# Three two-input VectorE operations of a graph kernel's first walk, with one input moved from SBUF to a PSUM bank

## The chip, the core and the metric

The kernel runs on one NeuronCore of a Trainium2 chip. Its engines are TensorE (PE in the profile: matrix products, results into PSUM), VectorE (DVE), ScalarE (ACT), GpSimd (POOL) and SyncE (SP, which here only issues DMAs). Every engine works through its own list of instructions in order; engines wait for each other through semaphores. The metric is the device time of one execution, in microseconds (us). Before the change it is 4217.95 us, the median of three runs that lie between 4216.07 and 4218.65.

## The reference

The computation is two graph layers over 12500 nodes of 128 features and 200000 edges, sorted by their destination node `dst`. The edges' source nodes `src` are in no order. For the first walk, this matters:

```python
h = relu(x @ W_ft + b_ft)
pos = h[:, :3]
dpos = pos[src] - pos[dst]                 # one row per edge
dist = norm(dpos); dist_norm = dist / max(dist)
transformed = h[src] @ W_conv + b_conv
# four views: weights from dist and dpos, summed per dst, normalised, two small layers
...
# second layer: sums over the same edges, but grouped by src
w = edge_weight / deg[src]
out = segment_sum(w[:, None] * h1[dst], src)
```

So the first walk over the edges has two tasks: to fetch the row of every edge's source node and measure its distance to the destination, and to sort the edges (index and weight) by their source node for the second layer.

## The kernel before, in words

An early stage writes `node_table`, a row of 132 values for each node. The first walk then goes over 157 spans of 1280 edges, each span as ten tiles of 128 edges (one edge in each partition, `SPT` = 10). In each span:

- **GpSimd** (`gather`, line 896) fetches source rows from `node_table`: one indirect DMA for each of six or seven of the ten tiles. The row numbers come from SBUF (`w_at_src`). The other three or four tiles, the late ones, get their positions through TensorE instead. GpSimd also writes sorted records back (`scatter`, line 909), one indirect DMA for every pair of spans in the first 96 spans (paired spans) and one for every span in the last 61 (single spans).
- **ScalarE** turns indices into selection matrices (`find_slots`, `find_late`), stages the row numbers of the next span (`stage_index`, line 930, after a wait for the gathers of the span before), and casts the bucket marks (`cast_hot`).
- **TensorE** (`body`, in this order): counts earlier edges of the same bucket (`count_earlier`, into the PSUM tile `w_pf`), multiplies marks by records (`record`, lines 1070), spreads indices, picks destination positions (`pick_positions`, `w_pd`) and late source positions (`pick_late`, `w_pg`).
- **VectorE** (`body`, in this order): `split_window`; `measure` of the span before, which first waits for `w_pg`; `rank`; `mark` for the span after; `place`.

The change touches `mark` and `rank`. `mark` makes the bucket marks `w_hot`: 10 tiles by 49 buckets, 1 where a tile's edge falls in a bucket (line 1192). TensorE's counts turn them into each edge's slot number. `rank` reduces the counts to `w_slot_no` (line 1242), makes the slot marks `w_slot_hot` of 10 by 56 (line 1245), and multiplies them by the edge's record of two numbers (line 1251, two instructions, into `w_vals`). All of lines 1192, 1245 and 1251 are TENSOR_TENSOR instructions whose two inputs both lie in SBUF. After a result that the next instruction needs, VectorE waits on a semaphore of its own (`Chain.link`).

GpSimd's gather of span q waits for the staged row numbers, for the store of the rows that lie in its buffer, and for `measure` of span q - 2 (two buffers).

Of the kernel before, what the change touches and what calls it, by code (L numbers as in the profile page):

```python
# [116 lines left out]
def resnorm_gnn(nc, x, src, dst, edge_weight, W_ft, b_ft, W_conv, b_conv, velocity_factor,  # L117
# [52 lines left out]
    with top:  # L170
# [528 lines left out]
        with nc.If(is_sorted()):  # L699

            with ExitStack() as ctx:
# [45 lines left out]
                slot_hot = tensor(ctx, "w_slot_hot", [P, SPT, CELL])  # L747
# [8 lines left out]
                pf = bank(ctx, "w_pf", [P, SPT, NB])  # L756
# [3 lines left out]
                 picked, grid_picked, masked_ready, measured, measure_step, hot_ready, hot_cast,  # L760
                 prefixed, ranked_ready, rank_step, vals_ready, recorded, taken, cell_ready,
# [5 lines left out]
                        "masked_ready", "measured", "measure_step", "hot_ready", "hot_cast", "prefixed",  # L767
# [255 lines left out]
                def _(pe):  # L1023
# [22 lines left out]
                    def count_earlier(q):  # L1046

                        pe.wait_ge(hot_ready, q.n + 1)
                        after(pe, ranked_ready, q.n)
                        nc.tensor.matmul(pf[:, :, :], before_b[:, :], hot[q.h][:, :, :],  # L1050
                                         start=True, stop=False, skip_group_check=True)
# [76 lines left out]
                def _(dve):  # L1128
# [58 lines left out]
                    def mark(q):  # L1187
                        if outside(q):
                            return
                        after(dve, prefixed, q.n - 1)  # L1190
                        after(dve, hot_cast, q.n - 1)
                        nc.vector.tensor_tensor(
                            hot[q.h][:, :, :], hi_iota[:, :].unsqueeze(1).to_broadcast([P, SPT, NB]),
                            bucket[:, tiles(q)].unsqueeze(2).to_broadcast([P, SPT, NB]),
                            ALU.is_equal).then_inc(hot_ready, 1)
# [42 lines left out]
                    def rank(q):  # L1238

                        dve.wait_ge(prefixed, q.n + 1)  # L1240
                        chain = Chain(dve, rank_step, q.n)
                        nc.vector.tensor_reduce(slot_no[:, tiles(q)], pf[:, :, :], axis=AX.X,
                                                op=ALU.max).then_inc(ranked_ready, 1)
                        dve.wait_ge(ranked_ready, q.n + 1)
                        chain.link(nc.vector.tensor_tensor(
                            slot_hot[:, :, :],
                            cell_iota[:, :].unsqueeze(1).to_broadcast([P, SPT, CELL]),
                            slot_no[:, tiles(q)].unsqueeze(2).to_broadcast([P, SPT, CELL]), ALU.is_equal))
                        after(dve, recorded, q.n - 1)
                        for w in range(2):  # L1250
                            last = nc.vector.tensor_tensor(
                                vals[q.h][:, w, :, :], slot_hot[:, :, :],
                                pair[:, w, tiles(q)].unsqueeze(2).to_broadcast([P, SPT, CELL]),
                                ALU.mult)
                        last.then_inc(vals_ready, 1)
# [1915 lines left out]
```

## Time and profile before

| | before |
|---|---|
| median of three runs | 4217.95 us (4216.07 to 4218.65) |
| span of the profiled execution | 4231.4 us |
| busy over the whole span | PE 79%, DVE 73%, ACT 67%, POOL 68% |
| first walk, first and last gather start | 139.6 and 1631.4 us |
| gathers of the first walk (line 896) | 1021, mean 1018 ns |
| scatters of the first walk (line 909) | 109 |

The profile gives the span of one execution, from its first to its last instruction, and no separate time of that execution for what lies around it. The span alone is 13.4 us (0.3%) longer than the median of the timed runs. Busy shares over the whole span are averages over stages with different limits; the rows further down are therefore cut to the first walk. Register, branch and semaphore instructions and the issue of DMAs by SP and ACT do not count as busy. For POOL, a gather's row is the time in which GpSimd prepares the transfer.

### The profile page before, as it was taken

Reading aid. Unit: us, or ns where it says so; the run is one execution under the profiler, and the core shown is the slowest. Engines: PE = TensorE matmul, PEld = TensorE weight load, DVE = VectorE, ACT = ScalarE, POOL = GpSimd, SP = SyncE. Lnnn points to the kernel's source line nnn. Section 1 sums busy time; section 2 is a strip of 40 time slices with the busy share of each in tenths; the row PEclk is TensorE's granted clock in tenths of the full one; section 3 lists DMA queues with packets and bytes.
Section 4 is the critical chain, followed back from the end, with each engine's and each line's share of the span. In section 5 each row is a group of like instructions: output and inputs, shape, how many; then the busy total and the mean of one; then the engine's idle time right before and its main releaser. Section 6 shows DMA issues by size and latency. Waiting matters only on the chain. (4 is left out here: it accounts for less than half of the span.)

```text
span 4231.4 us, 113593 instructions
## 1 busy us (share of the span) xinstructions
PE 3339.0 (79%) x30222; PEld 3086.3 (73%) x30222; DVE 3104.4 (73%) x9431; ACT 2820.5 (67%) x6760; POOL 2866.4 (68%) x2930
## 2 busy tenths in 40 slices
PE   6478777777767773588888825886899999999998
PEld 4367666666666662488888724775899999999998
DVE  2777777777777777888888875665677777777776
ACT  3477777777777774466666612443777877777786
POOL 3577777777777773477777710575777777777775
PEclk9688988889888886799999968998999999999999
DMA  5344444444343442477777794675333333333332
GB/s 157 90 115 118 115 118 115 118 114 121 108 109 109 111 111 53 113 197 197 192 199 195 196 268 129 204 224 170 80 74 76 75 74 73 74 73 76 76 73 55
DMA packets 592006, 522.81 MB, mean 124 GB/s; under 512 B 329973, under 2 KB 485697, under 8 KB 591911
## 3 DMA queue, kind: packets, MB, share of 16 engines
q1 hardware_dynamic: 454310, 291.51, 24.8%
q0 software_dynamic: 94192, 195.52, 20.3%
q10 hardware_dynamic: 43409, 34.66, 2.6%
q8 instruction: 41, 0.67, 0.1%
q14 instruction: 54, 0.44, 0.0%
HBM read 343.60 MB, written 177.79 MB: 123 GB/s over the span
## 5 line engine op out<-in xcount | busy, mean ns | idle before, releaser
L896 POOL DMA_INDIRECT w_src_row<-node_table,w_at_src x1021 | 1039.5, 1018 | 318.6 <-issue 274.5
L2530 POOL DMA_INDIRECT edge_room<-h_table,g_at_dst x980 | 937.8, 957 | 312.1 <-issue 268.4
L1663 PE MATMUL w_pw<-w_weighed,w_row_in 128*128 128x224 f32 x3140 | 629.6, 359 | 202.6 <-ACT w_weighed L1630 106.0
L1663 PEld LDWEIGHTS w_pw<-w_weighed,w_row_in 128*128 128x128 f32 x3140 | 592.3, 192 | 239.8 <-DMA w_row_in<-node_table,w_at_late 117.9
L1676 POOL DMA_INDIRECT w_row_in<-node_table,w_at_late x549 | 558.2, 1017 | 215.2 <-issue 149.3
L2661 PE MATMUL g_ps<-edge_room,g_same 128*128 128x129 f32 x3920 | 481.4, 278 | 0.0
L1630 ACT ACTIVATE w_weighed<-w_put,aberr_room 128x56 f32<-128x56 f32 x1570 | 398.4, 329 | 106.8 <-DVE w_put L1594 105.6
L2661 PEld LDWEIGHTS g_ps<-edge_room,g_same 128*128 128x128 f32 x3920 | 454.2, 192 | 0.0
L2761 DVE TENSOR_TENSOR g_pick<-g_sp,g_node_f 128x1024 bf16<-128x1024 f32 x196 | 239.6, 1222 | 260.8 <-PE g_sp L2625 237.7
L2749 DVE TENSOR_SCALAR g_same<-g_iota_f,g_lo,g_record 128x256 f32<-128x256 f32 x1176 | 409.9, 416 | 8.1 <-DVE g_lo L2739 8.1
L2673 PE MATMUL g_ps<-edge_room,g_win_same 128*128 128x129 f32 x3136 | 394.6, 279 | 10.8 <-ACT edge_room L2582 10.8
L1601 DVE TENSOR_TENSOR w_weighed<-w_put,aberr_room 128x280 f32<-128x280 f32 x942 | 368.9, 447 | 41.3
L2094 POOL DMA_INDIRECT early_room<-h_low,pre_at x196 | 188.0, 959 | 278.1 <-DMA h_low<-h 218.7
L2673 PEld LDWEIGHTS g_ps<-edge_room,g_win_same 128*128 128x128 f32 x3136 | 367.3, 192 | 11.0 <-issue 11.0
L952 ACT ACTIVATE w_apart<-w_pr,w_neg_p 56x512 bf16<-56x512 f32 (+1 forms) x471 | 287.9, 611 | 103.1 <-PE w_pr L1030 77.9
L1210 DVE SCALAR_TENSOR_TENSOR w_masked<-w_tile_start,w_late_hi,w_pg 128x147 f32<-128x147 f32 x549 | 175.5, 365 | 245.5 <-PE w_pg L1096 240.0
L1083 PE MATMUL w_pd<-w_win_parts,w_pick 56*128 56x9 bf16 x1570 | 64.3, 165 | 360.6 <-ACT w_pick L956 355.5
L2547 ACT ACTIVATE src_lo<-g_iota_f,g_neg_lo 128x256 bf16<-128x256 f32 x784 | 334.0, 500 | 12.7 <-DVE g_in_win L2722 12.7
L2556 ACT ACTIVATE g_win_same<-src_hi,g_win_record 128x256 f32<-128x256 bf16 x784 | 334.2, 496 | 11.9 <-ACT src_hi L2551 4.5
L1083 PEld LDWEIGHTS w_pd<-w_win_parts,w_pick 56*128 56x128 bf16 x1570 | 50.4, 96 | 386.1 <-ACT w_pick L956 386.1
L2639 PE MATMUL g_pw<-g_held_part,g_pick 128*128 128x128 bf16 x4704 | 296.6, 220 | 38.4 <-DVE g_pick L2761 28.6
L1096 PE MATMUL w_pg<-w_grid_parts,w_pick_lo 128*128 128x147 bf16 x3294 | 326.6, 273 | 0.0
(323 smaller groups left out, 7037.1 us busy)
## 6 DMA issues: line engine op xcount, KB each, us to landing
gathered<-w_src_row SPq DMA_DIRECT2D x79, 462.0 KB
w_row_in<-gathered SPq DMA_DIRECT2D x79, 462.0 KB
aggT<-w_total SPq DMA_DIRECT2D x157, 224.0 KB
gathered<-w_src_row SPq DMA_DIRECT2D x78, 396.0 KB
w_row_in<-gathered SPq DMA_DIRECT2D x78, 396.0 KB
aggT<-w_zeros ACTq DMA_DIRECT2D x157, 159.5 KB
a_in<-aggT SPq DMA_DIRECT2D x50, 500.0 KB
a_again<-aggT SPq DMA_DIRECT2D x24, 1024.0 KB, 6.3
```

What stands on the lines that cost most here:

```text
L896: pool.indirect_dma_start(src_row[q.h][:, k, :], None, node_table, bass.IndirectOffsetOnAxis(ap=at_src[q.h][:, k:k + 1], axis=0),).then_in ...
L1096: last = nc.tensor.matmul(pg[a // 2][:, a % 2, :, :].rearrange("p c t -> p (c t)"), pick_lo[:, at:at + P], grid_parts[:, j, i, :, :].rearr ...
L1601: last = nc.vector.tensor_tensor(weighed[b % 4][:, :, v, :], put[b % 4][:, :, :], aberr[:, v, here].unsqueeze(2).to_broadcast([P, TPU, WIN ...
L1630: last = nc.scalar.activation(weighed[b % 4][:, k, v, :], put[b % 4][:, k, :], ACT.Copy, scale=aberr[:, v, bass.ds(u * TPU + k, 1)])
L1663: last = nc.tensor.matmul(pw[b % 4][:, :, :], row_in[s][:, b % 2 * TPU + k, 0:F], weighed[b % 4][:, k, :, :], start=(k == 0), stop=(k == T ...
L1676: pool.indirect_dma_start(row_in[s][:, 2 * TPU - LATES[s % 2] + a, :], None, node_table, bass.IndirectOffsetOnAxis(ap=at_late[s][:, a:a + ...
L2530: pool.indirect_dma_start(h_row[r][:, j, 0:F], None, h1_table, bass.IndirectOffsetOnAxis(ap=at_dst[r][:, j:j + 1], axis=0),).then_inc(rows ...
L2547: last = nc.scalar.activation(apart[:, j, :], iota_f[:, :], ACT.Abs, bias=neg_lo[q.h][:, r * PW + j:r * PW + j + 1])
L2556: last = nc.scalar.activation(win_same[e][:, j, :], equal[:, j, :], ACT.Copy, scale=win_record[q.h][:, r * PW + j, 1:2])
L2661: last = nc.tensor.matmul(ps[q.h][t][:, :], same[r][:, j, t * P:(t + 1) * P], rows_of(q, r, j), start=(r == 0 and j == 0), stop=False, ski ...
L2673: last = nc.tensor.matmul(ps[q.h][t][:, :], win_same[e][:, j, t * P:(t + 1) * P], win_row[e][:, j, :], start=False, stop=(r == PARTS - 1 a ...
L2749: last = nc.vector.tensor_scalar(same[r][:, j, :], iota_f[:, :], lo[r][:, j:j + 1], record[r][:, j, 1:2], ALU.is_equal, ALU.mult)
```

## The change

`w_pf`, the PSUM tile of the counts (490 of a bank's 512 values), becomes one view of a whole bank, `w_count_room`. The same bank now also holds, at other times, the slot marks (`slot_hot`, for five tiles at a time, 280 values, over the place of the counts), the ten slot numbers (`slot_here`) and the ten bucket numbers (`bucket_here`) at its end. The bucket numbers and the slot numbers are copied there by an added small TENSOR_SCALAR each. Each of the marks and products then has one input in PSUM and one in SBUF. The slot marks and products, one and two instructions of 560 elements before, become two and four instructions of 280. `count_earlier` may now overwrite the bank only after the products (`vals_ready`), where it waited for the reduction (`ranked_ready`).

```diff
-                slot_hot = tensor(ctx, "w_slot_hot", [P, SPT, CELL])
...
-                pf = bank(ctx, "w_pf", [P, SPT, NB])
+                count_room = bank(ctx, "w_count_room", [P, 4 * P])
+                pf = count_room[:, 0:SPT * NB].rearrange("p (k b) -> p k b", k=SPT)
+                slot_hot = count_room[:, 0:TPU * CELL].rearrange("p (k c) -> p k c", k=TPU)
+                slot_here, bucket_here = (count_room[:, at:at + SPT]
+                                          for at in (4 * P - 2 * SPT, 4 * P - SPT))
...
                     def count_earlier(q):
                         pe.wait_ge(hot_ready, q.n + 1)
-                        after(pe, ranked_ready, q.n)
+                        after(pe, vals_ready, q.n)
...
                     def mark(q):
-                        after(dve, prefixed, q.n - 1)
+                        after(dve, prefixed, q.n)
+                        nc.vector.tensor_scalar(bucket_here, bucket[:, tiles(q)], 0.0, None, ALU.add)\
+                            .then_inc(bucket_held, 1)
+                        dve.wait_ge(bucket_held, q.n + 1)
                         after(dve, hot_cast, q.n - 1)
                         nc.vector.tensor_tensor(
                             hot[q.h][:, :, :], hi_iota[:, :].unsqueeze(1).to_broadcast([P, SPT, NB]),
-                            bucket[:, tiles(q)].unsqueeze(2).to_broadcast([P, SPT, NB]),
+                            bucket_here.unsqueeze(2).to_broadcast([P, SPT, NB]),
                             ALU.is_equal).then_inc(hot_ready, 1)
...
                     def rank(q):
-                        chain.link(nc.vector.tensor_tensor(
-                            slot_hot[:, :, :],
-                            cell_iota[:, :].unsqueeze(1).to_broadcast([P, SPT, CELL]),
-                            slot_no[:, tiles(q)].unsqueeze(2).to_broadcast([P, SPT, CELL]), ALU.is_equal))
-                        after(dve, recorded, q.n - 1)
-                        for w in range(2):
-                            last = nc.vector.tensor_tensor(
-                                vals[q.h][:, w, :, :], slot_hot[:, :, :],
-                                pair[:, w, tiles(q)].unsqueeze(2).to_broadcast([P, SPT, CELL]),
-                                ALU.mult)
+                        chain.link(nc.vector.tensor_scalar(slot_here, slot_no[:, tiles(q)], 0.0, None, ALU.add))
+                        for i in range(2):
+                            half = slice(i * TPU, (i + 1) * TPU)
+                            chain.link(nc.vector.tensor_tensor(
+                                slot_hot, cell_iota[:, :].unsqueeze(1).to_broadcast([P, TPU, CELL]),
+                                slot_here[:, half].unsqueeze(2).to_broadcast([P, TPU, CELL]),
+                                ALU.is_equal))
+                            if i == 0:
+                                after(dve, recorded, q.n - 1)
+                            for w in range(2):
+                                last = nc.vector.tensor_tensor(
+                                    vals[q.h][:, w, half, :], slot_hot,
+                                    pair[:, w, bass.ds(q.chunk * SPT + i * TPU, TPU)].unsqueeze(2)
+                                    .to_broadcast([P, TPU, CELL]), ALU.mult)
+                            if i == 0:
+                                chain.link(last)
```

On VectorE, from the end of one span's `measure` to the start of the next `split_window`, this stands before (`w_pf` is the tile of the counts, and the last number of a row the elements in each partition):

```order
L1235 TENSOR_REDUCE edge_room<-w_dpos 128x10
L1242 TENSOR_REDUCE w_slot_no<-w_pf 128x10
L1245 TENSOR_TENSOR w_slot_hot<-w_cell_iota,w_slot_no 128x560
L1251 TENSOR_TENSOR w_vals<-w_slot_hot,w_pair 128x560 x2
L1192 TENSOR_TENSOR w_hot<-w_hi_iota,w_bucket 128x490
L1176 CAST w_win_parts<-w_pos_win 56x2x3
```

At the same place of VectorE's list this stands after the change (`w_count_room` is the PSUM bank, whichever part of it is read or written):

```order
L1242 TENSOR_REDUCE edge_room<-w_dpos 128x10
L1249 TENSOR_REDUCE w_slot_no<-w_count_room 128x10
L1252 TENSOR_SCALAR w_count_room<-w_slot_no 128x10
L1255 TENSOR_TENSOR w_count_room<-w_cell_iota,w_count_room 128x280
L1262 TENSOR_TENSOR w_vals<-w_count_room,w_pair 128x280 x2
L1255 TENSOR_TENSOR w_count_room<-w_cell_iota,w_count_room 128x280
L1262 TENSOR_TENSOR w_vals<-w_count_room,w_pair 128x280 x2
L1195 TENSOR_SCALAR w_count_room<-w_bucket 128x10
L1199 TENSOR_TENSOR w_hot<-w_hi_iota,w_count_room 128x490
L1180 CAST w_win_parts<-w_pos_win 56x2x3
```

Five instructions became ten. Nothing moved past anything else, and the lists of the other engines hold the same instructions as before.

## Rows read from the trace of the kernel before

**Rows 1.** Paired, single spans: us; PE, PEld, DVE, ACT, POOL busy (x); clock, DMA, GB/s.
```profile
255.00:1033.00 778.00, 602.91 (x6262) 528.96 (x6263) 585.49 (x1766) 594.96 (x1307) 596.38 (x592) 0.89 0.42 116
...
1033.00:1600.00 567.00, 411.14 (x4315) 358.52 (x4314) 410.95 (x1305) 418.92 (x981) 435.28 (x433) 0.85 0.40 110
```

**Rows 2.** Groups of instructions, POOL, first walk: xcount | busy us, mean ns.
```profile
L896 POOL DMA_INDIRECT w_src_row<-node_table,w_at_src x984 | 999.1, 1015 | 300.1 <-issue 264.5 <-DVE w_at_cell L1269 19.8 <-DMA gathered<-w_src_row 5.8
...
L909 POOL DMA_INDIRECT sorted_table<-w_rec_sb,w_at_cell x108 | 103.3, 956 | 38.2 <-issue 33.7 <-DVE w_at_cell L1269 2.5 <-DMA sorted_table<-w_rec_sb,w_at_cell 2.0
```

**Rows 3.** Lines 896 and 909 alone: shortest/median/longest ns, first and last start.
```profile
L896 POOL DMA_INDIRECT w_src_row<-node_table,w_at_src x1021: 940/947/1837, 139.6 to 1631.4; - x171
...
L909 POOL DMA_INDIRECT sorted_table<-w_rec_sb,w_at_cell x109: 898/917/1396, 187.6 to 1639.0; - x109
```

**Rows 4.** Timeline, single spans: start us, us, engine, line, operation.
```profile
1301.48 0.67 DVE L1242 TENSOR_REDUCE w_slot_no<-w_pf 128x490 f32 x1
...
1302.18 0.74 DVE L1245 TENSOR_TENSOR w_slot_hot<-w_cell_iota,w_slot_no 128x560 f32<-128x560 f32 x1
...
1303.04 1.39 DVE L1251 TENSOR_TENSOR w_vals<-w_slot_hot,w_pair 128x560 f32<-128x560 f32 x2
1303.09 1.53 POOL L896 DMA_INDIRECT w_src_row<-node_table,w_at_src  x1 [0.30 <-issue]
...
1304.36 0.66 DVE L1192 TENSOR_TENSOR w_hot<-w_hi_iota,w_bucket 128x490 bf16<-128x490 bf16 x1
1304.93 0.94 POOL L896 DMA_INDIRECT w_src_row<-node_table,w_at_src  x1 [0.30 <-issue]
```

**Rows 5.** Timeline, the last walk.
```profile
3300.81 1.23 DVE L2761 TENSOR_TENSOR g_pick<-g_sp,g_node_f 128x1024 bf16<-128x1024 f32 x1 [0.97 <-PE g_sp L2625]
...
3301.24 0.94 POOL L2530 DMA_INDIRECT edge_room<-h_table,g_at_dst  x1 [0.30 <-issue]
```

**Rows 6.** The page's groups, last walk: gathers and marks.
```profile
L2530 POOL DMA_INDIRECT edge_room<-h_table,g_at_dst x980 | 937.8, 957 | 312.1 <-issue 268.4
...
L2761 DVE TENSOR_TENSOR g_pick<-g_sp,g_node_f 128x1024 bf16<-128x1024 f32 x196 | 239.6, 1222 | 260.8 <-PE g_sp L2625 237.7
```

**Rows 7.** Groups of POOL, paired spans only (255 to 1033 us).
```profile
L896 POOL DMA_INDIRECT w_src_row<-node_table,w_at_src x550 | 557.0, 1013 | 167.8 <-issue 150.7 <-DVE w_at_cell L1269 8.5 <-DVE edge_room L1235 3.4
L909 POOL DMA_INDIRECT sorted_table<-w_rec_sb,w_at_cell x42 | 41.6, 990 | 14.1 <-issue 14.1
```

**Rows 8.** Groups of POOL, single spans only (1033 to 1600 us).
```profile
L896 POOL DMA_INDIRECT w_src_row<-node_table,w_at_src x376 | 382.8, 1018 | 114.6 <-issue 97.9 <-DVE w_at_cell L1269 10.1 <-DMA gathered<-w_src_row 2.7
L909 POOL DMA_INDIRECT sorted_table<-w_rec_sb,w_at_cell x57 | 53.2, 934 | 17.4 <-issue 17.4
```

**Rows 9.** DVE's waits and marks, paired spans (255 to 1033 us).
```profile
L1210 DVE SCALAR_TENSOR_TENSOR w_masked<-w_tile_start,w_late_hi,w_pg 128x147 f32<-128x147 f32 x294 | 94.4, 365 | 124.9 <-PE w_pg L1096 120.9
...
L1192 DVE TENSOR_TENSOR w_hot<-w_hi_iota,w_bucket 128x490 bf16<-128x490 bf16 x84 | 55.6, 662 | 0.0
```

**Rows 10.** DVE's waits, single spans (1033 to 1600 us).
```profile
L1210 DVE SCALAR_TENSOR_TENSOR w_masked<-w_tile_start,w_late_hi,w_pg 128x147 f32<-128x147 f32 x202 | 64.1, 365 | 98.9 <-PE w_pg L1096 98.5
```

**Rows 11.** Timeline, DVE: a chain of small operations, then three masks.
```profile
1318.17 0.17 DVE L1178 CAST w_win_parts<-w_win_rest 56x6 bf16<-56x6 f32 x1
1318.37 0.16 DVE L1179 TENSOR_TENSOR w_win_parts<-w_win_rest,w_win_parts 56x6 bf16<-56x6 f32 x1
1318.48 0.92 DVE L1210 SCALAR_TENSOR_TENSOR w_masked<-w_tile_start,w_late_hi,w_pg 128x147 f32<-128x147 f32 x3
```

**Rows 12.** Groups of DVE, first walk: a reduction from PSUM and one from SBUF.
```profile
L1242 DVE TENSOR_REDUCE w_slot_no<-w_pf 128x490 f32 x142 | 94.9, 668 | 9.3 <-issue 5.1 <-PE w_pf L1054 1.5
...
L1224 DVE TENSOR_REDUCE w_late_pos<-w_masked 128x9 f32<-128x441 f32 x76 | 45.8, 603 | 0.0
```

**Rows 13.** Waits of PE and ACT, paired spans.
```profile
PE w_pd L1083 <- ACT w_pick L956: 175.9, 85, 4.8
...
ACT w_at_src L930 <- DMA w_src_row<-node_table,w_at_src: 102.9, 58, 4.5
```

More of the change, by code:

```diff
@@ L755, in resnorm_gnn @@
                 pd = bank(ctx, "w_pd", [P, 2, TPU, 9])
-                pf = bank(ctx, "w_pf", [P, SPT, NB])
+                count_room = bank(ctx, "w_count_room", [P, 4 * P])
[3 more added lines that the diff above has]
+                                          for at in (4 * P - 2 * SPT, 4 * P - SPT))
+                assert SPT * NB + 2 * SPT <= 4 * P and TPU * CELL <= SPT * NB
                 rec = bank(ctx, "w_rec", [P, 2, CELL])
@@ L759, in resnorm_gnn @@
                  slots_ready, late_staged, grid_split, win_split, split_step, spread, seen, pick_ready,
-                 picked, grid_picked, masked_ready, measured, measure_step, hot_ready, hot_cast,
-                 prefixed, ranked_ready, rank_step, vals_ready, recorded, taken, cell_ready,
+                 picked, grid_picked, masked_ready, measured, measure_step, bucket_held, hot_ready,
+                 hot_cast, prefixed, ranked_ready, rank_step, vals_ready, recorded, taken, cell_ready,
                  run_ready, end_step, place_found) = (
@@ L766, in resnorm_gnn @@
                         "split_step", "spread", "seen", "pick_ready", "picked", "grid_picked",
-                        "masked_ready", "measured", "measure_step", "hot_ready", "hot_cast", "prefixed",
+                        "masked_ready", "measured", "measure_step", "bucket_held", "hot_ready", "hot_cast", "prefixed",
                         "ranked_ready", "rank_step", "vals_ready", "recorded", "taken",
@@ L1048, in count_earlier @@
                         pe.wait_ge(hot_ready, q.n + 1)
-                        after(pe, ranked_ready, q.n)
-                        nc.tensor.matmul(pf[:, :, :], before_b[:, :], hot[q.h][:, :, :],
+                        after(pe, vals_ready, q.n)
+                        nc.tensor.matmul(pf, before_b[:, :], hot[q.h][:, :, :],
                                          start=True, stop=False, skip_group_check=True)
@@ L1240, in rank @@
                         dve.wait_ge(prefixed, q.n + 1)
-                        chain = Chain(dve, rank_step, q.n)
-                        nc.vector.tensor_reduce(slot_no[:, tiles(q)], pf[:, :, :], axis=AX.X,
+                        chain = Chain(dve, rank_step, 4 * q.n)
+                        nc.vector.tensor_reduce(slot_no[:, tiles(q)], pf, axis=AX.X,
                                                 op=ALU.max).then_inc(ranked_ready, 1)
                         dve.wait_ge(ranked_ready, q.n + 1)
-                        chain.link(nc.vector.tensor_tensor(
-                            slot_hot[:, :, :],
-                            cell_iota[:, :].unsqueeze(1).to_broadcast([P, SPT, CELL]),
-                            slot_no[:, tiles(q)].unsqueeze(2).to_broadcast([P, SPT, CELL]), ALU.is_equal))
-                        after(dve, recorded, q.n - 1)
-                        for w in range(2):
-                            last = nc.vector.tensor_tensor(
-                                vals[q.h][:, w, :, :], slot_hot[:, :, :],
-                                pair[:, w, tiles(q)].unsqueeze(2).to_broadcast([P, SPT, CELL]),
-                                ALU.mult)
+                        chain.link(nc.vector.tensor_scalar(slot_here, slot_no[:, tiles(q)], 0.0, None, ALU.add))
[14 more added lines that the diff above has]
+                                chain.link(last)
                         last.then_inc(vals_ready, 1)
```

## The prediction

> **What bounds the kernel now.** I cut the trace to the first walk, since nothing else changes. The busy time by stage comes first: in 778 us of paired spans and 567 us of single spans no engine is over 77% busy, and POOL has 596.4 us of 778 and 435.3 of 567 [rows 1]. Busy time alone names no bound here. POOL's groups do. In the paired spans, 550 gathers and 42 scatters hold 557.0 + 41.6 us, and the idle time ahead of them, 167.8 + 14.1 us, is 0.31 us for each; together 780.5 us, the whole window [rows 7]. In the single spans the same sum is 382.8 + 53.2 + 114.6 + 17.4 = 568.0 us of 567 [rows 8]. The idle time is "issue" nearly throughout, a fixed 0.30 us between two transfers. So POOL goes from one indirect DMA straight to the next and waits for nobody: it is the bound. The other engines wait for it in the end. DVE waits 124.9 us for `w_pg` over 84 paired spans, 1.49 us a span, and 98.9 us over 58 single spans, 1.71 a span [rows 9, 10]; ACT waits 102.9 us in the paired window for rows that the gathers bring [rows 13].
>
> A span takes 778/84 = 9.26 us paired and 567/58 = 9.78 us single. The counts come from the masks, three or four in turn in a span: 294/3.5 = 84 and 202/3.5 = 58 [rows 1, 9, 10].
>
> **Why a gather isn't always 0.94 us.** Over the walk the mean gather is 1015 ns, but the median of this line is 947 and the shortest 940; for the scatter 956 against 917 [rows 2, 3]. Most are at the floor and some are much longer. The timeline shows which: the gather at 1303.09 starts 0.05 us after the two products of line 1251 and takes 1.53 us; the next, at 1304.93, starts as the marks of line 1192 end and takes 0.94 [rows 4]. Reading through the walk like this, gathers that overlap lines 1192, 1245 or 1251 carry the excess. The last walk has the counterpart: there the long TENSOR_TENSOR (line 2761, 1222 ns) has one input in PSUM (`g_sp`) and one in SBUF, and the gather that starts at 3301.24 us, while it runs, takes 0.94 [rows 5]; 980 gathers of that walk have a mean of 957 ns [rows 6]. The changed operations have exactly this kind of inputs, so I expect their gathers to fall to about 947.
>
> The Trainium skill (SBUF — State Buffer, "Who interferes with whom") says that a DVE instruction with two SBUF inputs contends with a GpSimd instruction that reads SBUF, but also that `tensor_tensor` was seen not to stall DMAs, since preparing descriptors needs the write side (its authors call this inferred). By the second half the change would free nothing. The trace sides with the first half: 1.53 us beside a TENSOR_TENSOR with two SBUF inputs, 0.94 beside one with a PSUM input.
>
> **The gain on POOL.** Gathers: 984 x (1015 - 947) ns = 67 us. Scatters: 108 x (956 - 917) ns = 4 us [rows 2, 3]. Sum 71 us. As periods: paired (550 x 1.252 + 42 x 1.222)/84 = 8.81 us a span, with 0.947 + 0.305 for a gather and 0.917 + 0.305 for a scatter, against 9.26; single (376 x 1.252 + 57 x 1.222)/58 = 9.32 against 9.78 [rows 3, 7, 8]. That is 96 x 0.45 + 61 x 0.46 = 71 us again. Bounds: nothing (the stretch stays) and some 75 us (shortest instead of median).
>
> **The cost on DVE.** All new work is on DVE, between `measure` and `split_window`, and none of it lies beside other DVE work. From start to start of the timeline, a step is elements/0.96 ns plus a fixed part: 0.70 us after the reduction of 490 (0.51 + 0.19), 0.86 after the marks of 560 (0.58 + 0.28; two waits follow), 1.32 for the two products of 560 (2 x 0.58 + 0.15) [rows 4]; a chained operation of 6 elements takes a step of 0.20 [rows 11]. I work with these.
> - Copy of the slot numbers, 10 elements, chained: +0.20.
> - Slot marks in halves: 0.29 + 0.28 and 0.29 + 0.19 = 1.05 against 0.86: +0.19.
> - Products in halves: 0.29 + 0.07, 0.29 + 0.19, then 0.29 + 0.07 twice = 1.56 against 1.32: +0.24. The 0.07 is the spacing of two products with no wait between them, half of 0.15.
> - Copy of the bucket numbers, followed by two waits: +0.29. The marks themselves (490 elements) stay.
>
> Sum +0.92 us a span. Price of PSUM as an input: the reduction of 490 from PSUM takes 668 ns, 158 beyond its elements, that of 441 from SBUF 603 ns, 144 beyond [rows 12]: 14 ns, taken as nothing; likewise line 2761 has 1222 - 1067 = 155 ns beyond its 1024 elements [rows 6]. As the upper bound I take the three masks of 147 elements, which read PSUM and follow each other without a wait: 0.92 us in all with 0.365 for one, so (0.92 - 0.365)/2 = 0.28 apart, 0.13 beyond the elements instead of 0.07 [rows 9, 11], +0.06 for each. No row shows DVE writing to PSUM. From below it could save up to the 0.14 us of a fixed part in each of the four such instructions; from above it may cost the same 0.06 again. I take zero, since reads differ by 14 ns.
>
> A sentence on the page: the Trainium skill (VectorE: DVE Perf Modes, "The TRN2 errata") gives 58 cycles fixed for SBUF sources and 120 for PSUM sources, an estimate of 65 ns more for each of seven instructions, 0.45 us a span. The two reductions show 14 ns and don't bear it out.
>
> **Does DVE still fit?** DVE's need is the period less its wait: 9.26 - 1.49 + 0.92 = 8.69 us paired, against POOL's 8.81; single 9.78 - 1.71 + 0.92 = 8.99 against 9.32 [rows 9, 10]. So the cover is 1.49 us and nearly all of it goes: 0.92 to the new work and 0.45 to the shorter period, with 0.12 left. That cannot be used in full, because the loads alternate: spans with six gathers, light for POOL, have four late tiles, heavy for DVE (line 1210 has three or four masks). Two buffers let POOL run ahead by about a span. For paired spans I take 8.95 us, for single ones 9.36.
>
> What waits behind DVE's longer chain: the count of the next span needs `w_hot`, the record product needs `w_vals`, both on PE. PE has 2.07 us a span of waiting for ACT ahead of `w_pd` (175.9/85) [rows 13]; this hides 0.92 us of later marks. The new wait of `count_earlier` for `vals_ready` costs nothing, since it waits for `w_hot` anyway, which DVE makes after the products. `mark`'s wait for `prefixed` was passed by `rank` just before.
>
> **Sum.** Paired 96 x (9.26 - 8.95) = 30 us, single 61 x (9.78 - 9.36) = 26 us: 56 us. The profiled span is 4231.4 us, so it would become 4175; against the median of the timed runs 4217.95 - 56 = 4162 us.
>
> **Rivals.**
> - *POOL stays the only bound.* DVE's last 0.12 us is enough, since POOL's stalls now average out over two buffers. Gain 71 us, 4147 us. For it: the need is below POOL's in both stages. Against it: 0.12 us is 1.4% of a span, with alternating loads.
> - *DVE becomes the bound in the paired spans.* With +0.06 for each of the seven instructions that read PSUM, +0.42: 9.11 us paired, 9.41 single. Gain 96 x 0.15 + 61 x 0.37 = 37 us, 4181 us. For it: the spacing of the masks; against it the reductions. The skill's fixed cycles, above, would give nearly this.
> - *DVE slower than POOL ever was.* On top of 0.42, each of the five new waits costs another 0.10, as the step after line 1245 is 0.09 longer than that after line 1242 [rows 4]: in all 0.92 + 0.42 + 0.50 = 1.84 us. Paired 7.77 + 1.84 = 9.61, single 8.07 + 1.84 = 9.91: 96 x 0.35 + 61 x 0.13 = 42 us lost, 4260 us. It decides from about +1.6 us a span on, where paired spans lose as much as single ones gain. Against it: chained small operations step by 0.20 with their waits in [rows 11].
> - *The stretch stays.* If gathers are held by VectorE's writes or by any long VectorE operation, POOL keeps 9.26 and 9.78 and DVE's cover takes the 0.92: 4218 us. Against it: rows 5.
>
> **How the numbers follow.** The forecast (gain 45 to 65 us) has 0.50, POOL alone 0.20, DVE binding (gain 9 to 45) 0.17, DVE slower 0.08, no change 0.05. About 0.2% (8.4 us) is what a measurement tells from no change. Faster 0.87, same 0.05, slower 0.08. For 8 in 10 I leave out the slower case and most of no change: the range goes from 4143, the full gain with the shortest transfers, to 4205, a gain of 13.
>
> **What would show it.** Right: gathers of line 896 with a mean near 950 to 960 ns, DVE's wait for `w_pg` down to 0.2 to 0.4 us a span, spans of 8.95 and 9.36 us, POOL's idle time beyond 0.30 ended now and then by `measure` or the staged index. Wrong: gathers still at 1015 ns (the cause of the stretch), or new TENSOR_SCALAR and half-size steps well above 0.20 and 0.48 us (DVE's price), or PE's `w_pg` arriving later, with POOL waiting for DVE throughout.

## The result and the profile after

The changed kernel takes 4180.16 us (median of four runs, 4177.61 to 4184.93), the kernel before in the same measurement 4218.3 us. The ratio is 0.9908, with a 95% interval of 0.9894 to 0.9922: 33 to 45 us gained, 38 in the medians. The forecast was 4162 us, with a range of 4143 to 4205.

Lines 900 and 913 of the changed kernel are lines 896 and 909 of before. This view gives shortest/median/longest ns and the first and last start, and answers to [rows 3]:

```profile
L900 POOL DMA_INDIRECT w_src_row<-node_table,w_at_src x1021: 938/944/1839, 140.7 to 1580.6; - x171
...
L913 POOL DMA_INDIRECT sorted_table<-w_rec_sb,w_at_cell x109: 895/915/1007, 188.3 to 1589.8; - x109
```

The last gather starts at 1580.6 us instead of 1631.4. The median hardly moved; what went is the tail. The groups of POOL (xcount | busy us, mean ns | idle before, and what ended it) show it in the mean, first over the paired spans (255 to 1005 us), which answer to [rows 7]:

```profile
L900 POOL DMA_INDIRECT w_src_row<-node_table,w_at_src x543 | 513.5, 946 | 168.8 <-issue 154.8 <-DVE edge_room L1242 9.4 <-DMA gathered<-w_src_row 2.4
L913 POOL DMA_INDIRECT sorted_table<-w_rec_sb,w_at_cell x42 | 41.4, 986 | 27.0 <-issue 27.0
```

The mean gather fell from 1013 to 946 ns. But the 42 scatters now have 27.0 us of idle time ahead of them, 0.64 us each, where they had 14.1. That is the one new thing on POOL. In DVE's groups of the paired spans the wait for `w_pg` is less than a third of what it was, 38.5 us where [rows 9] has 124.9:

```profile
L1217 DVE SCALAR_TENSOR_TENSOR w_masked<-w_tile_start,w_late_hi,w_pg 128x147 f32<-128x147 f32 x290 | 90.5, 364 | 38.5 <-PE w_pg L1100 37.2 <-issue 0.7
```

The timeline (start us, us, engine, line, operation), DVE and POOL, in a paired span, answers to [rows 4]:

```profile
650.75 0.67 DVE L1249 TENSOR_REDUCE w_slot_no<-w_count_room 128x490 f32 x1
...
651.46 0.17 DVE L1252 TENSOR_SCALAR w_count_room<-w_slot_no 128x10 f32 x1
651.66 0.45 DVE L1255 TENSOR_TENSOR w_count_room<-w_cell_iota,w_count_room 128x280 f32<-128x280 f32 x1
...
652.24 0.81 DVE L1262 TENSOR_TENSOR w_vals<-w_count_room,w_pair 128x280 f32<-128x280 f32 x2
...
652.38 0.94 POOL L900 DMA_INDIRECT w_src_row<-node_table,w_at_src  x1 [0.30 <-issue]
...
653.08 0.46 DVE L1255 TENSOR_TENSOR w_count_room<-w_cell_iota,w_count_room 128x280 f32<-128x280 f32 x1
653.62 0.94 POOL L900 DMA_INDIRECT w_src_row<-node_table,w_at_src  x1 [0.30 <-issue]
653.68 0.81 DVE L1262 TENSOR_TENSOR w_vals<-w_count_room,w_pair 128x280 f32<-128x280 f32 x2
...
654.40 0.16 DVE L1195 TENSOR_SCALAR w_count_room<-w_bucket 128x10 f32 x1
654.60 0.67 DVE L1199 TENSOR_TENSOR w_hot<-w_hi_iota,w_count_room 128x490 bf16<-128x490 bf16 x1
...
654.87 0.94 POOL L900 DMA_INDIRECT w_src_row<-node_table,w_at_src  x1 [0.30 <-issue]
655.18 0.15 DVE L1279 TENSOR_TENSOR w_place_at<-w_reached,w_start 128x1 f32 x1
655.37 0.15 DVE L1282 TENSOR_SCALAR w_at_cell<-w_place_at 128x1 int32<-128x1 f32 x1
...
656.54 0.98 POOL L913 DMA_INDIRECT sorted_table<-w_rec_sb,w_at_cell  x1 [0.73 <-issue]
```

Three things are to be seen. The gather at 652.38 starts while the products run and that at 654.87 while the marks run; both take 0.94 us, where one that starts with the products in [rows 4] has 1.53. The stretch from the start of the reduction to the start of `place` is 655.18 - 650.75 = 4.43 us. Before, it was 1304.93 - 1301.48 = 3.45 (`place` started there together with the gather of the last of [rows 4]): DVE's work grew by 0.98 us a span. And the scatter at 656.54 sat idle for 0.73 instead of 0.30 us; its addresses (`w_at_cell`) were finished at 655.52, 1.02 us earlier. The view names "issue". But of the 20 scatters between 200 and 1560 us that sat idle for more than 0.36 us, 19 start 0.95 to 1.02 us after the end of their addresses, and no scatter in this stretch starts sooner after them: they wait for `place`.

**A bookkeeping for all kernels.** POOL's first walk is 1021 gathers with a fixed pause, so two numbers describe a kernel: the mean gather (page, whole walk), and the idle time above the usual 0.305 us, summed over all pauses longer than 0.36 us of the timeline and divided by the spans. Periods run from mark to mark (`w_hot`): 92 paired spans, 60 single ones. Each row is one profiled execution; the times are those of the timed runs. The kernel before was profiled twice.

| kernel | mean gather, ns | period paired / single, us | long idle paired / single, us a span | DVE's wait for w_pg, us a span | time, us |
|---|---|---|---|---|---|
| before, first profile | 1018 | 9.23 / 9.77 | 0.02 / 0.00 | 1.43 / 1.72 | 4218.3 |
| before, second profile | 1010 | 9.18 / 9.70 | 0.01 / 0.00 | 1.39 / 1.69 | 4225.6 |
| changed | 949 | 8.97 / 9.35 | 0.21 / 0.02 | 0.45 / 0.53 | 4180.2 |
| sbuf_twin | 1025 | 9.27 / 9.88 | 0.02 / 0.02 | 0.77 / 1.04 | 4237.2 |
| marks_only | 999 | 9.09 / 9.68 | 0.02 / 0.00 | 1.19 / 1.63 | 4211.3 |
| rank_only | 961 | 8.98 / 9.45 | 0.14 / 0.02 | 0.57 / 0.82 | 4183.8 |
| place_early | 949 | 8.91 / 9.36 | 0.14 / 0.03 | 0.44 / 0.49 | 4174.9 |
| after_more | 949 | 9.05 / 9.37 | 0.28 / 0.06 | 0.29 / 0.27 | 4187.9 |
| whole | 949 | 8.86 / 9.33 | 0.09 / 0.03 | 1.01 / 1.34 | 4166.8 |
| whole_place | 949 | 8.86 / 9.30 | 0.08 / 0.01 | 1.14 / 1.27 | 4168.0 |
| whole_twin | 1003 | 9.16 / 9.68 | 0.02 / 0.02 | 1.20 / 1.67 | 4217.9 |
| both_walks | 949 | 8.86 / 9.30 | 0.09 / 0.00 | 1.02 / 1.30 | 4126.7 |

The time follows from the two POOL columns, if the second profile of before is the base. Changed kernel: 1021 x (1010 - 949) ns = 62 us freed, 96 x 0.21 + 61 x 0.02 = 21 us given back, 41 us net; measured 38. With the first profile as base it would be 49.

### The profile page after: what moved, and what is told of

It reads as the page before. It is cut to its first block and busy times, and to the rows that moved or that the text cites. A ratio compares the mean times of both kernels' runs of the same rounds, so it can differ in the third digit from the quotient of the medians.

```text
span 4183.3 us, 115292 instructions
## 1 busy us (share of the span) xinstructions
PE 3333.1 (80%) x30222; PEld 3071.3 (73%) x30222; DVE 3200.5 (77%) x10216; ACT 2819.8 (67%) x6760; POOL 2790.1 (67%) x2930
## 5 line engine op out<-in xcount | busy, mean ns | idle before, releaser
L900 POOL DMA_INDIRECT w_src_row<-node_table,w_at_src x1021 | 968.6, 949 | 324.9 <-issue 285.2
L1689 POOL DMA_INDIRECT w_row_in<-node_table,w_at_late x549 | 558.7, 1018 | 215.2 <-issue 149.3
L960 ACT ACTIVATE w_pick<-w_apart,w_one_c 56x512 bf16<-56x512 bf16 (+1 forms) x471 | 306.2, 650 | 15.3
L1100 PE MATMUL w_pg<-w_grid_parts,w_pick_lo 128*128 128x147 bf16 x3294 | 316.4, 267 | 0.0
L2652 PEld LDWEIGHTS g_pw<-g_held_part,g_pick 128*128 128x128 bf16 x4704 | 277.4, 98 | 47.9 <-DVE g_pick L2774 35.9
```

Of the source, the lines that this page charges most:

```text
L900: pool.indirect_dma_start(src_row[q.h][:, k, :], None, node_table, bass.IndirectOffsetOnAxis(ap=at_src[q.h][:, k:k + 1], axis=0),).then_in ...
L1689: pool.indirect_dma_start(row_in[s][:, 2 * TPU - LATES[s % 2] + a, :], None, node_table, bass.IndirectOffsetOnAxis(ap=at_late[s][:, a:a + ...
L2652: last = nc.tensor.matmul(pw[e][:, j, :], pick[e][:, j, i, :], held_part[k][:, r * PW + j, i, :], start=(i == 0 and k == 0), stop=(i == BL ...
```

## The experiments

The ratios below are to the kernel before, which ran beside them in each of three groups of measurements (15 timed runs in each, medians 4220.7, 4223.1 and 4220.3 us, all between 4213.4 and 4229.2). The first group has `sbuf_twin`, `whole`, `marks_only` and `rank_only`, the second `place_early`, `whole_place`, `after_more` and `before_again`, the third `whole_twin` and `both_walks`.

### Is it the port? The same instructions with both inputs in SBUF

`sbuf_twin` is the changed kernel with the three helpers in SBUF:

```diff
-                slot_hot = count_room[:, 0:TPU * CELL].rearrange("p (k c) -> p k c", k=TPU)
-                slot_here, bucket_here = (count_room[:, at:at + SPT]
+                marks_room = tensor(ctx, "w_marks_room", [P, 4 * P])
+                slot_hot = marks_room[:, 0:TPU * CELL].rearrange("p (k c) -> p k c", k=TPU)
+                slot_here, bucket_here = (marks_room[:, at:at + SPT]
```

> The changed kernel, with slot marks, slot numbers and bucket numbers in one SBUF tensor instead of the PSUM bank; the same ten VectorE instructions. Theory (gathers are held while VectorE reads two SBUF tensors; the change works by the PSUM input): the gathers of the first walk are back at about 1015 ns, spans at 9.26 and 9.78 us, 4218 us (4210 to 4230), since VectorE's extra 0.87 us a span fits into its 1.49 us of waiting. Rival (the shorter operations, 280 elements instead of 560, free GpSimd): gathers stay near 950 ns, about 4180 us.

It takes 4237.15 us, ratio 1.0038 (1.0024 to 1.0052). The theory's direction holds, and the rival of the shorter operations falls: the page has a mean gather of 1025 ns.

```profile
L901 POOL DMA_INDIRECT w_src_row<-node_table,w_at_src x1021 | 1046.5, 1025 | 319.6 <-issue 284.7
```

Its timeline shows a gather that starts after the products (they end at 703.65) and 0.05 us after the marks, and is held by the marks alone:

```profile
702.84 0.81 DVE L1263 TENSOR_TENSOR w_vals<-w_marks_room,w_pair 128x280 f32<-128x280 f32 x2
...
703.76 0.67 DVE L1200 TENSOR_TENSOR w_hot<-w_hi_iota,w_marks_room 128x490 bf16<-128x490 bf16 x1
703.81 1.44 POOL L901 DMA_INDIRECT w_src_row<-node_table,w_at_src  x1 [0.30 <-issue]
```

With only the place of the helpers changed, 4237.2 - 4180.2 = 57 us lie between the two kernels. The size missed: I expected no change against before, and it is 16 us slower. Its mean gather is 15 ns over the second profile of before, 15 us over 1021 gathers, and DVE still waited 0.77 and 1.04 us a span. So the new instructions did not cost by being DVE's bound. Where the 15 us come from can be counted, by what VectorE runs at the moment in which a gather starts. In the second profile of before, 234 gathers start inside slot marks or products and take 63 us more than 944 ns each, and 1 starts inside the marks. In `sbuf_twin` 286 start inside slot marks or products, which are half as long and hold them for 41 us, and 79 inside the marks, nearly all within 0.12 us of their start, for 36 us: 77 us against 63. The instructions are no worse in themselves; the gathers meet them at other moments.

### Without the cuts: `whole`, `whole_twin`

`whole` needs no halves. The slot marks stay in SBUF; of each product the other input, the record's numbers, is copied to PSUM. The small copies have no wait of their own behind them (what waits behind the first of them is the wait for the reduction), and the reduction writes the slot numbers straight into the bank (`hold` copies the bucket numbers of the next span):

```diff
-                        nc.vector.tensor_reduce(slot_no[:, tiles(q)], pf, axis=AX.X,
-                                                op=ALU.max).then_inc(ranked_ready, 1)
+                        nc.vector.tensor_reduce(slot_here, pf, axis=AX.X, op=ALU.max)\
+                            .then_inc(ranked_ready, 1)
+                        hold(q.back(-1))
                         dve.wait_ge(ranked_ready, q.n + 1)
+                        nc.vector.tensor_scalar(pair_here, pair[:, :, tiles(q)], 0.0, None, ALU.add)...
+                        nc.vector.tensor_scalar(slot_no[:, tiles(q)], slot_here, 0.0, None, ALU.add)...
+                        nc.vector.tensor_tensor(slot_hot[:, :, :], cell_iota..., slot_here..., ALU.is_equal)...
+                        dve.wait_ge(rank_step, 3 * q.n + 3)
...
+                                vals[q.h][:, w, :, :], slot_hot[:, :, :],
+                                pair_here[:, w, :].unsqueeze(2).to_broadcast([P, SPT, CELL]),
```

> Marks and products uncut (560 elements), slot marks in SBUF again; instead the slot numbers, the bucket numbers and the record's numbers are copied into the PSUM bank by small instructions with no wait behind them, so that every long operation still has one PSUM input. VectorE is about 0.6 us a span shorter than in the changed kernel. Theory (VectorE's longer chain costs the paired spans 0.2 us each, because POOL now and then waits for it): paired spans fall from 8.97 to about 8.8 us, single ones stay at 9.38; 4163 us (4158 to 4170), gathers at 946 ns. Rival (the rest is POOL's own time, or TensorE and ScalarE): 4180 us as the changed kernel.

4166.78 us, ratio 0.9874 (0.9859 to 0.9890); 4163 was expected. Its DVE timeline:

```profile
530.14 0.67 DVE L1252 TENSOR_REDUCE w_count_room<-w_count_room 128x10 f32<-128x490 f32 x1
530.72 0.16 DVE L1195 TENSOR_SCALAR w_count_room<-w_bucket 128x10 f32 x1
530.95 0.18 DVE L1256 TENSOR_SCALAR w_count_room<-w_pair 128x20 f32 x1
531.07 0.17 DVE L1258 TENSOR_SCALAR w_slot_no<-w_count_room 128x10 f32 x1
531.15 0.73 DVE L1260 TENSOR_TENSOR w_slot_hot<-w_cell_iota,w_count_room 128x560 f32<-128x560 f32 x1
531.91 1.38 DVE L1268 TENSOR_TENSOR w_vals<-w_slot_hot,w_count_room 128x560 f32<-128x560 f32 x2
533.22 0.66 DVE L1203 TENSOR_TENSOR w_hot<-w_hi_iota,w_count_room 128x490 bf16<-128x490 bf16 x1
```

From the reduction to the end of the marks' step (the next instruction starts at 533.79) it is 3.65 us, against 4.43 in the changed kernel and 3.45 before. The two copies without a wait behind them step by 0.12 and 0.08 us where the chained ones take 0.20; the first, with the wait for the reduction behind it, takes 0.23. DVE's wait is back at about 1.0 us a span, POOL's long idle fell from 0.21 to 0.09. In the bookkeeping: 62 - (96 x 0.09 + 61 x 0.03) = 52 us; measured 54.

In the changed kernel the products' PSUM input is their first, in `whole` their second; both have the same mean gather of 949 ns.

`whole_twin` is `whole` with the copies going to SBUF:

```diff
-                pair_here = count_room[:, 0:2 * SPT].rearrange("p (w k) -> p w k", w=2)
+                marks_room = tensor(ctx, "w_marks_room", [P, 4 * P])
+                pair_here = marks_room[:, 0:2 * SPT].rearrange("p (w k) -> p w k", w=2)
```

> The kernel with uncut operations (whole), with the three small copies going to an SBUF tensor instead of the PSUM bank: the same instructions, but every long operation has two SBUF inputs again. Theory (the port alone): gathers at 1006 to 1014 ns as in the kernel before, spans of 9.2 and 9.7 us, 4221 us (4215 to 4228); the 14 us that sbuf_twin was slower than that came from its cut operations. Rival (small copies with no wait hold GpSimd too, or the order of the instructions matters): 4235 us or more, or under 4200 us.

4217.91 us, ratio 0.9992 (0.9983 to 1.0001), gathers of 1003 ns. So the copies alone do nothing that can be told from no change, and the PSUM place of 10 + 10 + 20 numbers is worth 4217.9 - 4166.8 = 51 us, instruction for instruction (50 us if each is taken against the kernel before of its own group). This is the cleanest proof of the cause.

### The parts: `marks_only`, `rank_only`

`marks_only` has the changed `mark` and the `rank` of before; `rank_only` the changed `rank` and the `mark` of before.

> Only the bucket marks have their second input in PSUM; rank is as before. Theory: of the excess of the gathers the marks carry about 0.3 (their overlaps with gathers, 26 of 87 us), so the mean gather falls from 1015 to about 995 ns and the time by 22 us to 4196 us. Rival (marks are 2-byte tensors and hold nobody): gathers at 1015 ns, 4218 us.

4211.28 us, ratio 0.9979 (0.9970 to 0.9988): 9 us gained instead of 22. The mean gather is 999 ns.

> Only slot marks and products use PSUM; the bucket marks are as before. Theory: 0.7 of the excess goes, mean gather about 967 ns, 50 us gained on POOL less a few us that POOL waits for VectorE's longer chain: 4174 us (4168 to 4182), so about as fast as the changed kernel. Rival (the marks' share is the larger one): gathers above 990 ns, 4195 us or more.

4183.77 us, ratio 0.9913 (0.9898 to 0.9928), mean gather 961 ns. I had given the marks 0.3 of the excess, by how long they and gathers overlap. Against the second profile of before (1010 ns) the parts are 11 ns and 49 ns, together 60 of 61. That they add up doesn't show two separate holds: before the change hardly a gather starts inside the marks, and in `marks_only` it is the slot marks and products that hold for less, 51 us instead of 63, as gathers meet them at other moments.

The hold by the marks is seen in `rank_only`, where they alone still read two SBUF tensors. 61 gathers start inside them and take 13 us more than 944 ns each, which is the 12 ns between the means of `rank_only` and of the changed kernel. Another 123 start earlier and still run when the marks begin; none of these takes more than 0.95 us. One of each kind:

```profile
358.39 0.66 DVE L1196 TENSOR_TENSOR w_hot<-w_hi_iota,w_bucket 128x490 bf16<-128x490 bf16 x1
358.44 1.43 POOL L900 DMA_INDIRECT w_src_row<-node_table,w_at_src  x1 [0.30 <-issue]
...
382.71 0.94 POOL L900 DMA_INDIRECT w_src_row<-node_table,w_at_src  x1 [0.30 <-issue]
383.13 0.66 DVE L1196 TENSOR_TENSOR w_hot<-w_hi_iota,w_bucket 128x490 bf16<-128x490 bf16 x1
```

So a two-byte TENSOR_TENSOR does hold gathers, against the rival, and what counts isn't overlap but the start. A gather that starts 0.05 us after the marks takes 1.43 us, at 0.25 us 1.22, at 0.49 us 0.99: 0.94 us plus what is left of the marks, less 0.12. The same sum, with slot marks and products treated alike, comes within 0.04 us of 1005 to 1015 of the 1021 gathers in each of six profiles (both of before, `sbuf_twin`, `marks_only`, `rank_only`, `whole_twin`). Length of overlap, from which I had the 0.3, was the wrong measure.

### Where POOL waits now: `place_early`, `whole_place`

The place where `place` stands in VectorE's body:

```diff
                         measure(q.back(1))
+                        place(q.back(2))
                         if not outside(q):
                             rank(q)
                         mark(q.back(-1))
-                        place(q.back(2))
```

> The changed kernel with place, the step that gives the scatter its addresses, moved on VectorE ahead of rank and mark (it stood behind them). Theory (POOL's long idle times in the changed kernel, 20 us between 200 and 1560 us, most of them ahead of every second scatter, are waits for place at the end of VectorE's longer chain): they go, spans of 8.85 us paired, 9.40 single, about 4168 us (4163 to 4174). Rival (VectorE's whole work is the bound of the paired spans, wherever place stands): 4180 us, with the idle time now ahead of gathers.

4174.93 us, ratio 0.9888 (0.9873 to 0.9903): 5 us under the changed kernel instead of 12. The two stand in different groups, and against the kernel before of each it would be 10 us; the first walks of the two profiles, from first to last gather start, differ by 5.6 us (1434.2 against 1439.8). POOL's waits over the paired spans (us in total, times, longest) show that theory and rival each hold in part. The changed kernel first:

```profile
POOL sorted_table L913 <- issue: 27.0, 42, 3.8
POOL w_src_row L900 <- DVE edge_room L1242: 9.4, 31, 0.3
```

The same waits with `place` moved:

```profile
POOL w_src_row L900 <- DVE edge_room L1242: 16.5, 29, 1.4
POOL sorted_table L913 <- issue: 13.0, 42, 0.5
```

The scatters are back at 0.31 us each, so they had waited for `place`. But part of the time came back ahead of gathers, which now wait up to 1.4 us for `measure` (line 1242).

> The kernel with uncut operations (whole), and place ahead of rank and mark. Its POOL has 9.5 us of long idle times between 200 and 1560 us. Theory: some 6 us of them go, 4161 us (4157 to 4165), the fastest so far. Rival (those waits are not for place): 4167 us, as whole.

4168.04 us, ratio 0.9870 (0.9854 to 0.9885), no different from `whole` at 4166.78. In `whole` 8 scatters still started 0.95 to 1.02 us after their addresses, but with pauses of 0.43 to 0.57 us that cost little (1.5 us in all), so `place` is hardly late there. Of the long idle time that is left (0.08 us a span), the view of POOL's waits from 200 to 1560 us puts a part on `measure`, and the rest on "issue", which stays open:

```profile
POOL w_src_row L901 <- DVE edge_room L1246: 14.6, 35, 1.9
```

### How much slack has VectorE: `after_more`

```diff
+                        nc.vector.tensor_reduce(spare[:, :, :], masked[:, 0:2, :, :], axis=AX.X, op=ALU.add)
                         dve.wait_ge(rows_in[q.h], 16 * q.rows)
```

> The changed kernel with one more reduction of 294 elements on VectorE in each measure, whose result nobody reads: a step of 0.38 us a span that holds nobody's SBUF port. Theory (VectorE is at its limit in the paired spans): of 0.38 us some 0.25 come out in the paired spans and 0.05 in the single ones, 4180 + 27 = 4207 us (4195 to 4220). Rival (VectorE has slack, its wait for w_pg of 0.46 us a span, and the shortfall lies elsewhere): 4180 to 4186 us.

4187.9 us, ratio 0.9914 (0.9901 to 0.9928): 8 us more than the changed kernel, not 27 (3 us more against the kernel before of each group; the first walk of the profile is 9.0 us longer). The theory that VectorE is at its limit falls. Of 0.38 us added to each paired span 0.08 came out as a longer period (8.97 to 9.05), and DVE's wait for `w_pg` took the next 0.16 (0.45 to 0.29). The rest went into the smaller gaps of DVE and was not traced. VectorE costs here only through POOL's occasional waits, 0.21 to 0.28 us a span.

### A second profile of the kernel before

> The kernel before, once more, for a second profile. The first profile of it has a span of 4231 us, 13 us over the median of its timed runs; that of the changed kernel is only 3 us over. Theory (the profiler's execution of the kernel before is longer throughout, since it stretches the held gathers more often): again about 4231 us, first walk as long as in the first profile. Rival (that one execution was an outlier): about 4221 us, with the first walk 8 to 10 us shorter.

The span is 4220.0 us, not 4231.4, with timed runs at 4225.55 us, ratio 1.0006 (0.9996 to 1.0016). The rival holds: the first profile's span lies above every timed run of this program (the longest is 4229.2 us). Of the same program, this execution has

```profile
span 4220.0 us, 113593 instructions
...
L896 POOL DMA_INDIRECT w_src_row<-node_table,w_at_src x1021 | 1031.6, 1010 | 318.0 <-issue 272.6
```

and [rows 2] come from one whose gathers were 8 ns longer in the mean. Its first walk ran from 141.8 to 1623.8 us, 1482.0 us where the first profile has 1491.8. Which gathers start inside slot marks or products, and how early in them, differs from one execution to the next. All profiles of kernels without the hold have 949 ns.

### The same in the second walk: `both_walks`

In `whole` the second walk has POOL in the same state: gathers of 1017 ns in the mean, one directly behind the other (48 of the 215 us of idle time are one pause ahead of the first).

```profile
L1694 POOL DMA_INDIRECT w_row_in<-node_table,w_at_late x549 | 558.2, 1017 | 215.1 <-issue 146.0
```

Its marks and weighed products read two SBUF tensors as well. `both_walks` copies the slot numbers and weights of the next unit into an unused PSUM bank, behind the marks of this one:

```diff
+                    def hold_unit(u, h):
+                        nc.vector.tensor_scalar(slot_at[h], slot[:, at], 0.0, None, ALU.add)...
+                        nc.vector.tensor_scalar(aberr_at[h], aberr[:, :, at], 0.0, None, ALU.add)...
...
-                                slot[:, here].unsqueeze(2).to_broadcast([P, TPU, WIN]),
+                                slot_at[h].unsqueeze(2).to_broadcast([P, TPU, WIN]),
                                 ALU.is_equal).then_inc(put_ready, 1)
+                                hold_unit(u + 1, 1 - h)
...
-                                    aberr[:, v, here].unsqueeze(2).to_broadcast([P, TPU, WIN]),
+                                    aberr_at[h][:, v, :].unsqueeze(2).to_broadcast([P, TPU, WIN]),
```

> The kernel with uncut operations (whole), and the same done in the second walk: the five slot numbers and twenty weights of a unit are copied into an unused PSUM bank one unit ahead, and the placement marks and the three weighed products read them there instead of in SBUF. In whole, gathers of the second walk take 1017 ns in the mean and POOL goes from one to the next (0.30 us apart), TensorE waits for the rows. Theory: they fall to about 950 ns, up to 549 x 0.067 = 37 us; VectorE has 2.07 us of work in a unit of 2.31 us, and 0.1 us is added, so 25 us come out, 4142 us (4130 to 4155). Rival (VectorE becomes the bound of the second walk, or the rows' landing sets its pace): 4160 us or more.

4126.67 us, ratio 0.9779 (0.9766 to 0.9792): 40 us under `whole`, more than the 25 expected, and the fastest kernel of this study by far. The page:

```profile
L1711 POOL DMA_INDIRECT w_row_in<-node_table,w_at_late x549 | 518.4, 944 | 215.1 <-issue 142.3
```

549 x (1017 - 944) ns = 40 us, all of it in the time. The two copies cost almost nothing, as the timeline shows:

```profile
2001.02 0.44 DVE L1625 TENSOR_TENSOR w_put<-count_f,w_unit_room 128x280 f32<-128x280 f32 x1
2001.21 0.95 POOL L1711 DMA_INDIRECT w_row_in<-node_table,w_at_late  x1 [0.30 <-issue]
...
2001.37 0.16 DVE L1615 TENSOR_SCALAR w_unit_room<-edge_room 128x5 f32 x1
2001.44 0.17 DVE L1617 TENSOR_SCALAR w_unit_room<-aberr_room 128x20 f32 x1
2001.52 1.15 DVE L1635 TENSOR_TENSOR w_weighed<-w_put,w_unit_room 128x280 f32<-128x280 f32 x3
```

From the marks to the products is 0.50 us with two copies between; in `whole` the same step is 0.58 us without them (2001.15 to 2001.73 us in its timeline). They fill the time in which the products wait for the marks anyway. My 0.1 us a unit for them was too much.

## Why the prediction was right and wrong

The measured time lies in the range, but the gain, 38 us, lies under the 45 to 65 us to which I gave 0.50, and in the band that I gave to the rival of a bound on DVE.

- **The bound and the cause: right.** POOL went from transfer to transfer, and the excess of its gathers came from TENSOR_TENSOR instructions with two SBUF inputs. `whole` against `whole_twin` shows it with the same instructions on both sides, 51 us. One thing in it was too coarse: not every gather that overlaps lines 1192, 1245 or 1251 is held, only one that starts while such an instruction runs; and of the three lines, 1192 held hardly a gather before the change. The rival "the stretch stays" is out, and with it, for this kernel, the half-rule of the Trainium skill (SBUF — State Buffer, "Who interferes with whom") that `tensor_tensor` does not stall DMAs issued from GpSimd; the other half, that two SBUF inputs contend with a GpSimd instruction that reads SBUF, agrees.
- **The gain on POOL: right within its parts.** 71 us forecast, 70 by the first profile (1021 x (1018 - 949) ns), 62 by the second. Of the 4 us for the scatters about 1 came: the mean of all 109 went from 957 ns (953 in the second profile) to 945.
- **DVE's extra work: right.** 0.92 us a span forecast, 0.98 measured. The copy of the slot numbers stepped 0.20 (651.46 to 651.66) as forecast. The second half of the marks took 0.60 (653.08 to 653.68) instead of 0.48, the copy of the bucket numbers 0.20 instead of 0.29. Reading and writing PSUM cost nothing that shows: 0.45 us for 280 elements is 0.16 beyond them. The extra fixed cycles that the Trainium skill gives for PSUM sources (VectorE: DVE Perf Modes, "The TRN2 errata") don't appear.
- **The periods after: right in size.** 8.95 and 9.36 us forecast, 8.97 and 9.35 measured.
- **What failed: the periods before, the first term of the sum.** I took 9.26 and 9.78 us from one profiled execution, whose span was 13.4 us over the median of the timed runs. I noted this and still set the absolute gain against the timed median. The second profile has 9.18 and 9.70. That is 96 x 0.08 + 61 x 0.08 = 12.6 of the 18 us by which the forecast is off. Not all of it is that execution's own: from mark to mark the first profile has 9.23 and 9.77, and the rest is the rounded count of 84 and 58 spans, 96 x 0.03 + 61 x 0.01 = 3.5 us. With the second profile the same sum is 96 x 0.21 + 61 x 0.35 = 42 us, inside the measured 33 to 45. What is left, 4 us, is within the interval.
- **The cover, half right.** I called DVE's remaining 0.12 us a span decisive and expected POOL's new idle time to be ended by `measure` or the staged index. The remaining wait is 0.45 us, and the idle time stood ahead of the scatter, which waits for `place`, the last step of DVE's body; I had not named it in what waits behind DVE. Adding 0.38 us to DVE cost 8 us, not the 27 of a bound. So 8.95 was the right number by luck, from a picture of VectorE that was too tight.
- **The cover on TensorE was thinner than said.** I costed the later marks at nothing, behind TensorE's waits for ScalarE. In the changed kernel TensorE's counts do wait for the marks now and then, 21.8 us over 84 paired spans, which no row of before had. Whether this costs time isn't shown: PE's wait for ACT ahead of `w_pd` fell from 175.9 to 139.2 us meanwhile. The wait in the changed kernel:

```profile
PE w_count_room L1054 <- DVE w_hot L1199: 21.8, 22, 1.5
```

- **The rival "DVE becomes the bound"** gave 4181 us, almost the measured time, and is wrong all the same: its price for PSUM reads (0.06 us each) is not there, and its periods (9.11 and 9.41) are not the measured ones. A right total from a wrong step shows why the steps have to be measured.

## What to carry to other kernels

Where GpSimd's indirect DMAs set the pace, compare the mean of one with its median or shortest. If the long ones start while a TENSOR_TENSOR of VectorE with two SBUF inputs runs, the tail can be removed by giving each such instruction one small broadcast input in PSUM, copied there by a short instruction without a wait of its own. Copy the small operand, not the large one: this avoids cutting the operations and most of the added waits (13 us here). Look for every other stage in the same state (40 us here, more than the original change). Before a difference of durations goes against a timed median, see how far the profiled span stands from it; if it stands over it, part of the tail may be that execution's own.

## What the runs showed of the hardware

- A VectorE TENSOR_TENSOR with two SBUF inputs holds an indirect DMA of GpSimd that starts while it runs, almost until its own end: by up to 0.6 us for 560 fp32 elements (1.53 instead of 0.94 us, [rows 4]) and up to 0.49 for 490 bf16 elements (1.43, `rank_only`). One that has started before is not held (123 beside the marks in `rank_only`, the longest 0.95 us). One input in PSUM, whether the first or the second, leaves it at 0.94. Reductions, copies and operations with one SBUF input beside gathers left means of 944 to 949 ns.
- VectorE itself is not slowed while it holds GpSimd: the products of 560 elements took 1.39 us for two in [rows 4] with the gather held, and 1.38 us in `whole`.
- The same gathers had means of 1018 and 1010 ns in two executions of one program, and 949 ns in every profile without the hold: the loss by the hold varies from execution to execution. The timed runs spread over 4213 to 4229 us for the kernel before and over 4164.3 to 4168.5 for `whole`, which fits, but the first are over 50 and the second 4.
- VectorE writes to PSUM at its usual pace: slot marks of 280 elements took 0.45 us into PSUM in the changed kernel and 0.45 into SBUF in `sbuf_twin`.
